# Router logits from gate columns in the attention operands, second normalisation on ScalarE

## The chip, the cores and the metric

The kernel runs on one core of a Trainium2 chip. The metric is the device time of one execution in microseconds (us); less is better. The engines are TensorE (PE), VectorE (DVE), ScalarE (ACT), GpSimd (POOL) and SyncE (SP, which starts transfers).

## What is computed

Two layers, each a gated cross-attention and a gated mixture of experts, on x of 4 x 1024 rows of 256 numbers, with a context of 77 rows of 192 per batch:

```python
x = x + tanh(g_xattn[0]) * xattn(layernorm(x), ctx)   # 16 heads of 64, softmax over 77 keys, @ Wo + bo
x = x + tanh(g_ffn[0]) * moe0(layernorm(x))
x = x + tanh(g_xattn[1]) * xattn(layernorm(x), ctx)
x = x + tanh(g_ffn[1]) * moe1(layernorm(x))
# moe0: scores = sigmoid(xf @ gate.T); best 2 of 8 by scores + expert_bias; relu(.)**2 experts, weight on the input
# moe1: logits = xt @ wg; best 2 of 8, softmax over the two; gelu experts, weight on the output
```

layernorm has no weights: (x - mean) / sqrt(var + 1e-5).

## The kernel before

A layer has three stages. **Preparation** makes, per batch, A = (Wq and the keys multiplied out, 256 x 1232 for 16 heads of 77 keys) and VW = (the values and Wo multiplied out, 1232 x 256 in 10 chunks of 128 rows). Both are kept as a high part, which ScalarE copies out of PSUM rounded to fp32r, and a low part, the remainder, which VectorE subtracts. TensorE makes A in four batches of six PSUM banks (line 563), then VW in four batches of five banks with two chunks each (line 579); ScalarE makes the high parts (787, 793), VectorE the low parts (960, 1186). In between, VectorE and GpSimd place the values in a padded tile (950, 1367). `PREP` counts these banks for the semaphores.

**Attention** goes over 32 tiles of 128 rows as a pipeline written out by hand. Every engine runs its own function `attention(s)` once a step, and in step s it works on several tiles at once: on tile s+2 (load, statistics, rstd, normalisation), s+1 (transposes of the normalised rows, high and low part), s (scores, maxima, exponentials), s-1 (division by the sum), s-2 (transposes of the probabilities, product with VW), s-3 (residual x1, second normalisation, logits), s-4 and s-5 (routing and scatter). Each engine works strictly in the order written. What a step does on each engine, as far as the change touches it:

- TensorE (lines 585 to 676): scores of head group 0 (products of three terms, lines 521 to 523); ranks (630, 631); transposes of probability chunks (597); transposes of xn1 (637); scores of groups 1 and 2; transposes of the last chunks; transposes of xn2 of tile s-3 (651); the attention product of tile s-2 into the PSUM bank YB, 10 chunks of three products with 256 columns (673), and in its middle, behind chunk 4, the logits of tile s-3 (659). Chunks 0 to 3, 4 to 7 and 8 to 9 wait for their low parts of the probabilities.
- VectorE (lines 975 to 1161), in this order: x1 = YB * gate + xr (1025); reciprocal of the sums (1043); statistics of x1 (1046, 1052); variance plus eps (1058); the first of three maxima (993); PTl, the low part of the probabilities, chunks 0 to 3 (983); EX times the reciprocals (1037); xn2 (1089); the slots of tile s-5 (1093); PTl, chunks 4 to 7; the expert numbers (1101); xTl (1109); the one-hot rows (1113); the second maximum; EX again; the third maximum; statistics of tile s+2 (1125, 1131); PTl, chunks 8 and 9; the rest of EX; variance plus eps of tile s+2 (1137); small routing instructions (1141 to 1154); xn1 of tile s+2 (1160).
- ScalarE (805 to 863): high parts of the probabilities (810) and of xn1 turned (835), 16 exponentials with their sums (822), in between the copy x2T of xn2 turned (843) and the read of the logits (853, with an exponential in layer 0; 855).
- GpSimd (1392 to 1416): rstd of tile s-3 (1397, a power of -0.5), the residual xr of tile s-2 plus bias (1401), rstd of tile s+2 (1406), and two scatters of tile s-5 (1414). Some late steps have remainders of expert weights (1389) too.
- SP (443 to 466): load of xin for tile s+3, which waits for xn1 of tile s+1 (446, 447); load of xr for tile s-2 (451); store of x1 of tile s-3 (455).

In the last steps of the stage the expert weights are loaded, split by ScalarE (801) and by VectorE and GpSimd (1171, 1389) into high and low parts. Then come tables of the tiles per expert and the **experts**, 71 tiles per layer, which the change does not touch but for one wait of SP.

## Time and profile before

| | us |
|---|---|
| median of the runs shown | 1365.58 |
| lowest run shown | 1362.07 |
| the profiled execution | 1358.32 |
| its span, first to last instruction | 1356.6 |
| TensorE busy | 1254.4 |
| VectorE busy | 1056.1 |
| ScalarE busy | 824.7 |
| GpSimd busy | 560.6 |

The profile is of one execution. All times in its rows are counted from the start of its span. "Busy" is the time in which at least one instruction of the engine was under way; instructions of one engine overlap, so the start of the next says more of what one cost than its own duration. In a timeline row the columns are start, duration, engine, line, operation, tile written and tiles read, shape, and, in brackets, the idle time before it and what ended that.

### The profile page before, as it was taken

What the parts mean: (1) busy time and instruction counts of PE and PEld (TensorE: products, weight loads), DVE (VectorE), ACT (ScalarE), POOL (GpSimd) and SP (SyncE); (2) the same over time, 40 slices, a digit from 0 to 9 for tenths busy, and PEclk for the clock granted to TensorE, in tenths of its full rate; (3) what the DMA queues carried; (4) which work ended last, traced back from release to release, by engine and by line L of the source; (5) the groups of instructions that cost most, each with busy time, mean ns of one, the idle gap of its engine ahead of it and who ended that gap; (6) DMA issues with size and microseconds to landing.
All of it is one profiled execution on the core that took longest, in us unless ns stands there. A gap on an engine that the chain in (4) does not pass through costs nothing.

```text
span 1356.6 us, 35235 instructions
## 1 busy us (share of the span) xinstructions
PE 1254.4 (92%) x8504; PEld 1137.2 (84%) x8505; DVE 1056.1 (78%) x3880; ACT 824.7 (61%) x3094; POOL 560.6 (41%) x586
## 2 busy tenths in 40 slices
PE   7989999999877999999998999999998569999997
PEld 6879999999765888888887898889887559999996
DVE  4769999999997666666666799999999856666664
ACT  3467777778753666666653777777777434444442
POOL 2403444444553244444461124343435624444444
PEclk9999999999888999999999999999998779999999
DMA  6101222124444344444440112121244324544443
GB/s 173 41 20 56 66 74 79 61 80 137 137 145 143 65 77 76 75 75 76 73 92 8 44 52 80 61 80 60 80 157 141 109 61 76 82 77 76 77 77 52
DMA packets 98206, 110.90 MB, mean 82 GB/s; under 512 B 11824, under 2 KB 88880, under 8 KB 98096
## 3 DMA queue, kind: packets, MB, share of 16 engines
q1 hardware_dynamic: 71504, 73.68, 18.4%
q0 software_dynamic: 26592, 35.93, 15.5%
q8 instruction: 48, 0.79, 0.3%
q14 instruction: 62, 0.51, 0.1%
HBM read 62.05 MB, written 47.51 MB: 81 GB/s over the span
## 4 chain that ended last, share of the span: by engine, by line
PE 48%; DVE 36%; issue 7%; POOL 3%; ACT 2%; DMA 1%; SPq 1%; POOLq 0%; DVEq 0%; ACTq 0%
PE SC L521 8%; PE SC L523 8%; PE SC L522 8%; DVE EX L1037 8%; PE PT L727 5%; DVE nmx L993 5%; DVE PTl L983 4%; PE SC L579 3%; DVE xn L1089 2%; PE MB L521 2%; PE MB L523 2%; PE MB L522 2%; POOL rstd L1406 2%; DVE x L1025 2%; PE PT L579 2%
## 5 line engine op out<-in xcount | busy, mean ns | idle before, releaser
L822 ACT ACTIVATE EX<-SC,nmx 128x77 f32<-128x77 f32 x1024 | 319.9, 347 | 51.1 <-DVE nmx L993 50.9
L822 ACT ACTIVATION_READ_ACCUMULATOR EX<-SC,nmx 128x1 f32 x1024 | 233.5, 228 | 0.0
L521 PE MATMUL YB<-VW,PTh 128*128 128x256 f32 x640 | 201.5, 315 | 3.4 <-DVE PTl L983 1.7
L522 PE MATMUL YB<-VW,PTh 128*128 128x256 f32 x640 | 184.8, 289 | 0.0
L523 PE MATMUL YB<-VW,PTl 128*128 128x256 f32 x640 | 184.5, 288 | 0.0
L1459 POOL DMA_INDIRECT x_between<-yt,spot x71 | 110.1, 1551 | 150.1 <-DMA x_between<-yt,spot 106.2
L1459 POOL DMA_INDIRECT out<-yt,spot x71 | 110.1, 1551 | 149.7 <-DMA out<-yt,spot 84.6
L1414 POOL DMA_INDIRECT expert_rows_in<-xn,slot x128 | 140.0, 1094 | 57.8 <-issue 28.9
L810 ACT ACTIVATE PTh<-PT 128x512 fp32r<-128x512 f32 (+1 forms) x192 | 103.1, 546 | 86.9 <-PE PT L597 86.9
L1406 POOL TENSOR_TENSOR rstd<-vre,neghalf 128x1 f32<-128x1 f32 x64 | 35.2, 550 | 278.4 <-DVE vre L1137 278.4
L521 PE MATMUL SC<-A,xTh 128*128 128x462 f32 (+1 forms) x384 | 141.4, 368 | 7.0 <-DVE xTl L1109 4.8
L521 PEld LDWEIGHTS YB<-VW,PTh 128*128 128x128 f32 x640 | 126.3, 197 | 11.5 <-DVE PTl L983 9.0
L522 PE MATMUL SC<-A,xTh 128*128 128x462 f32 (+1 forms) x384 | 134.8, 351 | 0.0
L523 PE MATMUL SC<-A,xTl 128*128 128x462 f32 (+1 forms) x384 | 134.7, 351 | 0.0
L522 PEld LDWEIGHTS YB<-VW,PTh 128*128 128x128 f32 x640 | 126.8, 198 | 0.0
L523 PEld LDWEIGHTS YB<-VW,PTl 128*128 128x128 f32 x640 | 126.1, 197 | 0.0
L521 PE MATMUL SC<-W,gTh 128*128 x284 | 124.8, 439 | 0.6 <-DVE gTl L1276 0.6
L1037 DVE TENSOR_TENSOR EX<-EX,rinv 128x539 f32<-128x539 f32 (+1 forms) x192 | 124.6, 649 | 0.0
L597 PE MATMUL PT<-ident,EX 128*128 128x128 f32 x640 | 102.4, 276 | 15.0 <-DVE PTl L983 15.0
L983 DVE TENSOR_TENSOR PTl<-PT,PTh 128x512 fp32r<-128x512 f32 (+1 forms) x192 | 112.1, 584 | 1.5 <-ACT PTh L810 1.2
L993 DVE TENSOR_REDUCE nmx<-SC 128x6 f32<-128x462 f32 (+1 forms) x192 | 109.9, 572 | 3.7 <-PE SC L523 3.4
L523 PE MATMUL SC<-W,gTl 128*128 x284 | 112.6, 397 | 0.0
(273 smaller groups left out, 3630.8 us busy)
## 6 DMA issues: line engine op xcount, KB each, us to landing
xgt<-expert_rows_in SPq DMA_DIRECT2D x142, 132.0 KB
Wraw<-in_up SPq DMA_DIRECT2D x16, 512.0 KB, 5.0
Wraw<-in_dn SPq DMA_DIRECT2D x16, 512.0 KB, 5.9
xin<-in_x SPq DMA_DIRECT2D x32, 128.0 KB, 2.1
xr<-in_x SPq DMA_DIRECT2D x32, 128.0 KB, 2.7
x_between<-x SPq DMA_DIRECT2D x32, 128.0 KB, 2.5
xin<-x_between SPq DMA_DIRECT2D x32, 128.0 KB, 2.1
xr<-x_between SPq DMA_DIRECT2D x32, 128.0 KB, 2.7
```

Source lines behind the costliest of these rows:

```text
L521: mm(ps, hi_w, hi_m, start=first, stop=False)
L522: mm(ps, hi_w, lo_m, start=False, stop=False)
L523: return mm(ps, lo_w, hi_m, start=False, stop=last)
L597: m = turn(PTB[g % 2][:, k * P:(k + 1) * P], EX[:, t.slot(2), c * P:(c + 1) * P], ident[:])
L727: m = turn(HT[t.slot(2)][:, c * P:(c + 1) * P], hh[:, t.slot(2), c * P:(c + 1) * P], ident[:])
L810: f(PTh[:, a:z, :].rearrange("p c n -> p (c n)"), PTB[g % 2][:, 0:(z - a) * P], ACT.Copy).then_inc(phi_d, 1)
L822: m = f(EX[:, q, h * NKEY:(h + 1) * NKEY], SC[g][:, k:k + NKEY], ACT.Exp, bias=nmx[:, q, h:h + 1], accum_out=esum[:, q, h:h + 1])
L983: v.tensor_tensor(PTl[:, a:z, :].rearrange("p c n -> p (c n)"), PTB[g % 2][:, 0:(z - a) * P], PTh[:, a:z, :].rearrange("p c n -> p (c n)") ...
L993: v.tensor_reduce(nmx[:, s.slot(2), a:z], SC[g][:, 0:(z - a) * NKEY].rearrange("p (h k) -> p h k", k=NKEY), AX.X, ALU.max, negate=True).th ...
L1037: v.tensor_tensor(e, e, rinv[:, r.slot(2), a:z].unsqueeze(2).broadcast_to([P, z - a, NKEY]), ALU.mult).then_inc(nrm_d, 1)
L1414: g.indirect_dma_start(out=xg, out_offset=bass.IndirectOffsetOnAxis(ap=slot[:, t.slot(4), k:k + 1], axis=0), in_=xn2[:, t.slot(4), :], in_ ...
L1459: g.indirect_dma_start(out=x, out_offset=bass.IndirectOffsetOnAxis(ap=spot[:, t.slot(4), :], axis=0), in_=yt[:, t.slot(4), :], in_offset=N ...
```

## The change

The logits of a row are (x1 - mean) * rstd times the gate matrix G. x1 is the sum of x, the gated attention output and the gated bias, so x1 G is the sum of three parts. The change takes these from products that are there already:

- **A gets 8 columns more** (1232 + 8, behind group 2): the gate matrix itself, high and low part. The scores of group 2 then also bring xn1 G for the tile. GpSimd makes std1 (the deviation of the row) and base1 = (column sums of G) * mean + (gated bias times G); VectorE's new from_x = std1 * xn1 G + base1 is x G plus bias.
- **VW gets 8 columns more** (256 + 8): the values times Wo G. The attention product brings them, and VectorE's new from_xy = gate * YB[256:264] + from_x is x1 G.
- VectorE's lg then subtracts mean * (sums of G). ScalarE applies rstd as the scale of its exponential (layer 0), or of the exponential of the difference (layer 1, which ranks lg without rstd).
- The transposes of xn2, the copy x2T and the logits products go. xn2 itself is made by ScalarE (an Identity with scale rstd and bias shift = -mean * rstd) at the end of its step, and only the scatter reads it.
- GpSimd adds eps to both variances, and makes shift, std1 and base1 (two instructions): six more small instructions a step.
- The first normalisation moves on VectorE: in step s, behind the statistics of x1, it makes xn1 of tile s+1, not of s+2 at the end of the step. Tile 0's is made at the end of the preparation.
- Preparation: TensorE turns bo (before A), multiplies G's sums and bo with G (`gate_sums`, after A of batch 0 in layer 0), turns Wo in two halves (`turn_wo`, after A of batches 1 and 2) and multiplies it with G (`wo_gate`, before VW); ScalarE copies the results. VW goes through all eight banks in 40 pieces of 264 columns instead of 20 of 512, and the loops of the stage are written out.
- SP's wait at the end of the experts is for the hidden rows instead of the products of the last tile. The layout of SBUF is adapted.

```diff
+                def gate_sums():
+                    pe.wait_ge(bo_c, 1)
+                    for k in range(LAYERS):
+                        for w in range(2):
+                            for c in range(KC):
+                                m = mm(YB[:, (2 * k + w) * E:(2 * k + w + 1) * E], ones[:] if w == 0 else boT[:, k, c],
+                                       gw_sb[:, k, c, :], start=(c == 0), stop=(c == KC - 1))
+                    m.then_inc(gs_mm, 1)
+                def turn_wo(part):
...
+                    for q in (2 * part, 2 * part + 1):
+                        for k in range(4):
+                            j, c = 2 * q + k // 2, k % 2
+                            m = turn((YB, MB)[q % 2][:, k * P:(k + 1) * P], wo_sb[:, j, c * P:(c + 1) * P], ident[:])
+                        m.then_inc(wo_t, 1)
+                def wo_gate():
+                    pe.wait_ge(wo_c, 4 * (l + 1))
+                    for j in range(PAIRS):
+                        for c in range(KC):
+                            m = mm(YB[:, j * E:(j + 1) * E], woT[:, j, c, :], gw_sb[:, l, c, :], start=(c == 0), stop=(c == KC - 1))
+                    m.then_inc(wg_mm, 1)
...
-                        cols = slice(HEADS[g][0] * NKEY, HEADS[g][1] * NKEY)
+                        cols = slice(HEADS[g][0] * NKEY, HEADS[g][1] * NKEY + (E if g == 2 else 0))
+                        if g == 2:
+                            wait(pe, zx_d, s.done(T0, less=1))
...
-                        for c in range(KC):
-                            m = turn(MB[:, D + c * P:D + (c + 1) * P], xn2[:, t.slot(4), c * P:(c + 1) * P], ident[:])
-                        m.then_inc(t2, 1)
...
-                            m = split3(YB[:, 0:D], PTh[:, c, :], PTl[:, c, :], hi_m, lo_m, c == 0, c == NCH - 1)
-                            if c == 4:
-                                logits()
+                            m = split3(YB[:, 0:DG], PTh[:, c, :], PTl[:, c, :], hi_m, lo_m, c == 0, c == NCH - 1)
...
-                        f(x2T[:], MB[:, D:2 * D], ACT.Copy).then_inc(x2t_d, 1)
...
                     exps(2)
+                    t = s.at(-3)
+                    if t.exists(NT):
+                        act.wait_ge(sh2, t.done(T0))
+                        wait(act, scat[t.slot(4)], t.at(-4).dmas(4, l * NT // 4, 2))
+                        f(xn2[:, t.slot(4), 0:D], x1[:, t.slot(2), :], ACT.Identity, scale=rstd[:, 1, t.slot(2):t.slot(2) + 1],
+                          bias=shift[:, t.slot(2):t.slot(2) + 1]).then_inc(xn2_d, 1)
...
+                        dve.wait_ge(zx_d, t.done(T0))
+                        v.scalar_tensor_tensor(out=from_xy[:, t.slot(2), :], in0=YB[:, D:DG], scalar=scale,
+                                               in1=from_x[:, t.slot(4), :], op0=ALU.mult, op1=ALU.add).then_inc(zy_d, 1)
...
                         v.bn_stats(bst[:, 1, t.slot(2), :], x1[:, t.slot(2), :]).then_inc(st2, 1)
+                    if s.c >= 0:
+                        first_norm(s.at(1))
...
-                        v.tensor_scalar(vre[:, 1, t.slot(2):t.slot(2) + 1], mv[:, 1, t.slot(2), 1:2], EPS, None,
-                                        ALU.add).then_inc(ve2, 1)
+                        v.scalar_tensor_tensor(out=lg[:, t.slot(2), :], in0=gc[:, l, l, :], scalar=mv[:, 1, t.slot(2), 0:1],
+                                               in1=from_xy[:, t.slot(2), :], op0=ALU.mult,
+                                               op1=ALU.subtract if l == 0 else ALU.add).then_inc(lg_d, 1)
...
-                        v.tensor_scalar(xn2[:, t.slot(4), 0:D], x1[:, t.slot(2), :], mv[:, 1, t.slot(2), 0:1],
-                                        rstd[:, 1, t.slot(2):t.slot(2) + 1], ALU.subtract, ALU.mult).then_inc(xn2_d, 1)
...
+                    if s.exists(NT):
+                        o = s.slot(4)
+                        dve.wait_ge(sc_mm, s.done(T0 * 3, 3))
...
+                        v.scalar_tensor_tensor(out=from_x[:, o, :], in0=SC[2][:, (HEADS[2][1] - HEADS[2][0]) * NKEY:][:, 0:E],
+                                               scalar=std1[:, o:o + 1], in1=base1[:, o, :], op0=ALU.mult,
+                                               op1=ALU.add).then_inc(zx_d, 1)
                     negmax(2)
...
+                        g.tensor_scalar(vre[:, 1, q:q + 1], mv[:, 1, q, 1:2], EPS, None, ALU.add).then_inc(ve2, 1)
...
+                        g.tensor_scalar(shift[:, q:q + 1], mv[:, 1, q, 0:1], rstd[:, 1, q:q + 1], -1.0,
+                                        ALU.mult, ALU.mult).then_inc(sh2, 1)
...
+                        g.tensor_scalar(vre[:, 0, q:q + 1], mv[:, 0, q, 1:2], EPS, None, ALU.add).then_inc(ve1, 1)
...
+                        g.tensor_tensor(std1[:, o:o + 1], vre[:, 0, q:q + 1], rstd[:, 0, q:q + 1], ALU.mult).then_inc(sd1, 1)
+                        g.tensor_scalar(base1[:, o, :], gc[:, l, 0, :], mv[:, 0, q, 0:1], None, ALU.mult).then_inc(zb_d, 1)
+                        pool.wait_ge(zb_d, 2 * t.done(T0) - 1)
+                        g.tensor_tensor(base1[:, o, :], base1[:, o, :], gc[:, l, 2, :], ALU.add).then_inc(zb_d, 1)
```

## Rows read from the trace of the kernel before

**Rows 1.** The page: the chain that ended last, by engine, share of the span.

```profile
PE 48%; DVE 36%; issue 7%; POOL 3%; ACT 2%; DMA 1%; SPq 1%; POOLq 0%; DVEq 0%; ACTq 0%
```

**Rows 2.** Busy time by stage: from:to length, engines, granted clock, DMA share, GB/s.

```profile
49.50:81.80 32.30, 29.84 (x138) 26.07 (x139) 20.22 (x57) 12.33 (x21) 3.74 (x17) 1.00 0.00 1
...
130.05:326.72 196.67, 195.66 (x1430) 181.12 (x1429) 193.07 (x778) 149.41 (x799) 87.19 (x106) 1.00 0.24 78
...
794.90:1007.30 212.40, 207.97 (x1498) 189.67 (x1497) 198.36 (x794) 158.72 (x861) 88.57 (x111) 1.00 0.24 80
```

**Rows 3.** Line 1025 in steady attention, layers 0 and 1: count, durations, first and last start.

```profile
L1025 DVE SCALAR_TENSOR_TENSOR x<-YB,tg,xr x22: 470/471/479, 130.1 to 326.7; 128x256 f32<-128x256 f32 x22
...
L1025 DVE SCALAR_TENSOR_TENSOR x<-YB,tg,xr x23: 470/471/484, 794.9 to 1007.3; 128x256 f32<-128x256 f32 x23
```

**Rows 4.** Timeline of VectorE, one tile of layer 0.

```profile
214.65 0.47 DVE L1025 SCALAR_TENSOR_TENSOR x<-YB,tg,xr 128x256 f32<-128x256 f32 x1
...
218.18 0.41 DVE L1089 TENSOR_SCALAR xn<-x,mv,rstd 128x256 f32<-128x256 f32 x1
218.50 0.69 DVE L1093 SCALAR_TENSOR_TENSOR slot<-xn,rt 128x2 uint32<-128x2 f32 x1
...
222.39 0.39 DVE L983 TENSOR_TENSOR PTl<-PT,PTh 128x256 fp32r<-128x256 f32 x1
...
223.39 0.22 DVE L1154 SCALAR_TENSOR_TENSOR xn<-rt,tg 128x2 f32<-128x2 f32 x1
...
224.12 0.47 DVE L1025 SCALAR_TENSOR_TENSOR x<-YB,tg,xr 128x256 f32<-128x256 f32 x1
```

**Rows 5.** Timeline of GpSimd, the same tile.

```profile
218.41 0.77 POOL L1401 TENSOR_TENSOR xr<-xr,tgbo 128x256 f32<-128x256 f32 x1 [1.11 <-DMA xr<-in_x]
223.15 0.55 POOL L1406 TENSOR_TENSOR rstd<-vre,neghalf 128x1 f32<-128x1 f32 x1 [3.97 <-DVE vre L1137]
```

**Rows 6.** Timeline of TensorE, the same tile.

```profile
215.98 0.38 PE L637 MATMUL XB<-ident,xn 128*128 128x128 f32 x2
...
218.97 0.38 PE L651 MATMUL MB<-ident,xn 128*128 128x128 f32 x2
219.10 0.36 PE L521 MATMUL YB<-VW,PTh 128*128 128x256 f32 x1
...
220.99 0.51 PE L659 MATMUL MB<-gw_sb,x2T 128*128 128x8 f32 x4
221.35 0.36 PE L521 MATMUL YB<-VW,PTh 128*128 128x256 f32 x1
...
222.83 0.39 PE L521 MATMUL YB<-VW,PTh 128*128 128x256 f32 x1 [0.17 <-DVE PTl L983]
...
223.53 0.28 PE L523 MATMUL YB<-VW,PTl 128*128 128x256 f32 x1
```

**Rows 7.** Timeline near the end of layer 1's attention, TensorE and VectorE.

```profile
1043.48 0.28 PE L523 MATMUL YB<-VW,PTl 128*128 128x256 f32 x1
...
1043.80 0.49 DVE L1025 SCALAR_TENSOR_TENSOR x<-YB,tg,xr 128x256 f32<-128x256 f32 x1 [0.51 <-PE YB L523]
```

**Rows 8.** Timeline of VectorE, one tile of layer 1.

```profile
818.10 0.82 DVE L1089 TENSOR_SCALAR xn<-x,mv,rstd 128x256 f32<-128x256 f32 x1
818.85 0.15 DVE L1093 SCALAR_TENSOR_TENSOR slot<-xn,rt 128x2 uint32<-128x2 f32 x1
...
823.71 0.47 DVE L1160 TENSOR_SCALAR xn<-xin,mv,rstd 128x256 f32<-128x256 f32 x1 [0.53 <-POOL rstd L1406]
```

**Rows 9.** Timeline of TensorE, the first VW products of layers 0 and 1.

```profile
49.51 2.86 PE L579 MATMUL SC<-wo_sb,VTZ 128*128 128x256 f32 x12 [3.04 <-DVE A L960]
...
714.38 1.99 PE L579 MATMUL SC<-wo_sb,VTZ 128*128 128x256 f32 x8 [2.35 <-DVE A L960]
```

**Rows 10.** Who waited for whom: total us, times, longest.

```profile
DVE x L1025 <- PE YB L523: 5.3, 4, 2.4
```

More of the change, by code:

```diff
@@ L257, in build @@
         ohr = sb("ohr", [P, 2, TOPK, E], F32, attn)
-        slot = sb("slot", [P, 4, TOPK], U32, attn)
+        std1 = sb("std1", [P, 4], F32, attn)
+        shift = sb("shift", [P, 2], F32, attn)
+        base1 = sb("base1", [P, 4, E], F32, attn)
+        from_x = sb("from_x", [P, 4, E], F32, attn)
+        from_xy = sb("from_xy", [P, 2, E], F32, attn)
+        lg = sb("lg", [P, 2, E], F32, attn)
         attn.close()
@@ new lines, in _ @@
+                wo_gate()
+                for b in range(B):
+                    if b == 0:
+                        pe.wait_ge(wg_d, l + 1)
+                    pe.wait_ge(vz_even, (l * B + b + 1) * PAIRS)
+                    pe.wait_ge(vz_odd, (l * B + b + 1) * PAIRS)
+                    for c in range(NCH):
+                        n = b * NCH + c
+                        if n < KC * 3:
+                            pe.wait_ge(prep_lo, L0 + (B - 1) * KC * 3 + n + 1)
+                        elif n >= len(BANKS):
+                            pe.wait_ge(prep_lo, L0 + PREP_A + n - len(BANKS) + 1)
+                        js = [j for j in range(PAIRS) if window(j)[0] <= c <= (j * PAIRK + PAIRK - 1) // P]
+                        for j in js:
+                            w = c - window(j)[0]
+                            m = mm(BANKS[n % len(BANKS)][:, 0:DG], VTZ[b % 2][:, j, w * P:(w + 1) * P],
+                                   wo_sb[:, j, :], start=(j == js[0]), stop=(j == js[-1]))
+                        m.then_inc(prep_mm, 1)
@@ L780, in _ @@
                     keys_and_values(l, range(0, KV, 2))
-                n = l * PREP
-                with act.Fori(0, B) as b:
+                if l == 0:
+                    act.wait_ge(bo_t, 1)
+                    f(boT[:].rearrange("p l c n -> p (l c n)"), MB[:], ACT.Copy).then_inc(bo_c, 1)
+                for b in range(B):
                     for k in range(KC * 3):
@@ L839, in attention @@
                     t = s.at(-3)
-                    if t.exists(NT):
-                        act.wait_ge(t2, t.done(T0))
-                        wait(act, lg_d, t.done(T0, less=1))
-                        f(x2T[:], MB[:, D:2 * D], ACT.Copy).then_inc(x2t_d, 1)
                     exps(1)
@@ L969, in _, with first_norm @@
                 low_a(B - 1)
-                n, h = n + B * KC * 3, h + B * KC * 3
+                n += PREP_A
                 T0, R0 = l * NT, l * NT // 2
                 scale = tg[:, l:l + 1]
+                def first_norm(n):
+                    if n.exists(NT):
+                        dve.wait_ge(rs1, n.done(T0))
+                        wait(dve, t1, n.done(T0, less=2))
+                        v.tensor_scalar(xn1[:, n.slot(2), :], xin[:, n.slot(2), :], mv[:, 0, n.slot(2), 0:1],
+                                        rstd[:, 0, n.slot(2):n.slot(2) + 1], ALU.subtract, ALU.mult).then_inc(xn1_d, 1)
                 def attention(s):
@@ L1051, in attention @@
                         gate(dve, "dve", st2, t.done(T0))
+                        wait(dve, sh2, t.done(T0, less=2))
                         v.bn_aggr(mv[:, 1, t.slot(2), :], bst[:, 1, t.slot(2), :]).then_inc(ag2, 1)
@@ L1063, in attention @@
                         else:
-                            gate(dve, "dve", z_d, ta.done(T0))
+                            gate(dve, "dve", lg_d, ta.done(T0))
                         v.max(top, score).then_inc(ra_d, 1)
@@ L1100, in attention @@
                         after_a(TOP[l] + 2)
+                        wait(dve, scat[ta.slot(4)], ta.at(-4).dmas(4, l * NT // 4, 2))
                         v.tensor_copy(meta_a[:, M_E:M_E + TOPK], i8[:, qa, 0:TOPK]).then_inc(ra_d, 1)
@@ L1130, in attention @@
                         gate(dve, "dve", st1, n.done(T0))
+                        wait(dve, zb_d, 2 * n.done(T0, less=2))
                         v.bn_aggr(mv[:, 0, n.slot(2), :], bst[:, 0, n.slot(2), :]).then_inc(ag1, 1)
@@ L1156, in attention @@
                                                op0=ALU.mult, op1=ALU.mult).then_inc(ra_d, 1)
-                    if n.exists(NT):
-                        dve.wait_ge(rs1, n.done(T0))
-                        wait(dve, t1, n.done(T0, less=2))
-                        v.tensor_scalar(xn1[:, n.slot(2), :], xin[:, n.slot(2), :], mv[:, 0, n.slot(2), 0:1],
-                                        rstd[:, 0, n.slot(2):n.slot(2) + 1], ALU.subtract, ALU.mult).then_inc(xn1_d, 1)
                     if isinstance(s.i, int):
```

235 lines of the change are left out of this document (129 added, 106 removed).

## The prediction, made before the changed kernel was built or timed

> **What bounds the kernel now.** I read the chain of waits by engine first [rows 1]: TensorE and VectorE carry 84% of it, so the end is set by these two, one after the other. The table by stage comes next [rows 2]. In the steady part of layer 0's attention (130.05 to 326.72) TensorE is busy for 195.66 us of 196.67 and VectorE for 193.07; ScalarE has 149.41 and GpSimd 87.19. In layer 1 (794.90 to 1007.30) it is 207.97 and 198.36 of 212.40. Two engines that are both full can't both be the bound, so the next view is the rhythm: the instruction that makes x1 runs once a tile, and its first and last start give (326.7-130.1)/21 = 9.36 us a tile in layer 0 and (1007.3-794.9)/22 = 9.65 in layer 1 [rows 3].
>
> The order of time inside one tile says who waits. On VectorE, layer 0 [rows 4], x1 starts at 214.65, the last probability remainder (PTl of chunks 8 and 9) at 222.39, and the next x1 at 224.12. TensorE has only one gap in this tile, 0.17 us at 222.83, and that is a wait for this PTl [rows 6]. TensorE's last attention product starts at 223.53; where x1 did wait for TensorE, it started 0.32 us after the start of that product (1043.48 to 1043.80) [rows 7]. So x1 could have begun at 223.85 and begins at 224.12: VectorE is the bound of the tile, with 0.27 us of slack on TensorE's side. The tile's last instruction before x1 is the normalisation of a coming tile (line 1160); in layer 1 it first waits 0.53 us for GpSimd's rstd [rows 8].
>
> A last part of VectorE's time is no work at all. At 218.41 GpSimd adds the bias to the residual (0.77 us), and VectorE's two-element slot instruction, started at 218.50, takes 0.69 [rows 4, 5]; undisturbed it takes 0.15 [rows 8]. So this addition costs VectorE 0.54 in that tile; in layer 1 it falls on xn2, which holds VectorE 0.75 (818.10 to 818.85) against 0.32 undisturbed (218.18 to 218.50), 0.43 lost [rows 4, 8].
>
> **The change on VectorE.** A tile loses xn2 (0.32 clean) and two variance additions, which GpSimd takes. It gains three instructions over 8 columns: from_xy behind x1, lg in the place of the second variance addition, and from_x ahead of the third maximum. The trace has none with these operands; nearest are two-element scalar_tensor_tensor instructions of 0.15 and 0.22 [rows 4, 8]. Since a start doesn't wait for the end of the one before, each costs between 0.07 (estimate, half of 0.15) and 0.22; I take 0.10. The first normalisation (0.32, same kind and size as xn2) moves from the end of a tile, behind PTl, to the beginning of the next, behind x1's statistics.
>
> This move decides. Its rstd is then an old one, so layer 1's 0.53 goes, and so do layer 0's smaller pauses. But the stretch from x1 to PTl gets longer: +0.32 (first normalisation) -0.32 (xn2) +0.10 +0.10 (from_xy, from_x) +0 (lg for the variance) = +0.20. Behind PTl, VectorE's remaining work shrinks from 1.73 (222.39 to 224.12 [rows 4]; taken for layer 1 too) to some 1.2. What is late next is TensorE: from PTl's start to the first product of chunk 8 takes 0.44, the six products 0.70 to the last start (+0.02 for 8 more columns), and 0.32 more to x1 [rows 6, 7]: 1.48. So the tile changes by +0.20 + 1.48 - 1.73 = -0.05, if the disturbance by the bias addition stays what it is. In layer 1, x1's statistics are followed by fewer small instructions, and first_norm fills part of a pause there too: I take -0.10.
>
> Does the disturbance stay? SP's load of xin is gated by the first normalisation, and the load of xr is behind it in SP's queue; both, and the store of x1 behind them, move some 1.5 us later in the tile (an estimate: x1 and the small ones behind it 1.0, then the normalisation's 0.47). So the bias addition moves from about 3.8 (218.41) to about 5 us behind x1, where a conversion, a one-hot comparison and a normalisation of EX stand between maxima and remainders read from PSUM. Either something is hit (0.43 to 0.54) or nothing is (0). The instructions that could be hit are as many as before, so I keep the loss; 0 stays as the low end.
>
> **On TensorE** a tile loses the two transposes (0.13, 218.97 to 219.10) and four logits instructions (0.36, 220.99 to 221.35) [rows 6], and gains 8 columns on 36 products, 288 columns. By the step between products (0.12 for 256 columns) that is about 0.13. Its own round comes to 9.47 - 0.17 - 0.13 - 0.36 + 0.13 = 8.9, below 9.4: it gains nothing by itself, and covers the rest. ScalarE loses one 256-column copy and gains one 256-column normalisation at the end of its tile; it is idle for a quarter of the stage [rows 2]. GpSimd gains six small instructions; at the 0.55 of rstd, the dearest small one [rows 5], that is 3.3 on top of 87.19/21 = 4.2, under 9.4. Both are hidden; the scatter, which now also waits for ScalarE's xn2, runs two tiles later.
>
> Steady part, 25 tiles a layer: -0.05x25 - 0.10x25 = -4. Ends of the range with the disturbance gone: -0.5x25 and -0.53x25 = -26; with three small instructions at 0.22 and a loss of 0.54 in both layers: about +13.
>
> **Preparation** gets longer. Before the first VW product TensorE waits 3.04 in layer 0 and 2.35 in layer 1 [rows 9]. Into layer 0 go 8 products of gate sums, 16 transposes of Wo, 16 products of Wo with the gate and a copy back. A logits product (two instructions) takes 0.18 in the stream [rows 6]; a transpose lies between 0.07 (0.13/2) and 0.19 (0.38/2), I take 0.12; copy with its two hand-overs 0.5. 8x0.18 + 16x0.12 + 16x0.18 + 0.5 = 6.7, less the 3.0 that the wait covers: +3.7. The transposes of bo fall into TensorE's wait for the last keys and values. In layer 1 the gate sums are absent and the first half of the transposes falls into a wait ahead of the third batch: 0.96 + 2.88 + 0.5 - 2.35 = +2.0. VW has 264 columns for 256: 3% of 29.84 [rows 2], +0.9 a layer. The first tile's normalisation now follows the last VW remainder, which is itself shorter: +0.2 a layer. Together +7.9. With products at twice that price it is +7 more; with cheaper transposes and more cover 3 less.
>
> **Tails.** x1 waited for TensorE four times, 5.3 us in all [rows 10], all in the tails, where TensorE waited for xn2: that can go, at most -5.3, and -1 from the shorter way to the last tile's logits. Against it, GpSimd's weight remainders come behind two more small instructions and hold VectorE later, and ScalarE's xn2 comes ahead of its weight conversion: some 0.5 in about six tiles a layer, +6. I take 0.
>
> **Sum:** -4 + 7.9 + 0 = +4. The profiled execution took 1358.32 (span 1356.6). The runs shown have a median of 1365.58; the profiled time and the two lower runs (1362.07, 1365.58) average 1362.0. I add 4 to that: 1366.
>
> **Rivals.** (B) The disturbance goes, because the later bias addition meets instructions that read PSUM, and the tails give their waits back: -4 - 22 + 7.9 - 5 = -23, 1339. For it: the maxima and remainders fill most of the stretch. Against: a conversion and a comparison stand in the middle.
>
> (C) Slower: the six new GpSimd instructions each hold up VectorE as the bias addition does. Three of them (the second variance, its shift, the first variance or its base) fall ahead of PTl, where the chain has no slack; at 0.22 each it is +0.66x50 = +33, with the preparation about 1399. It decides from any hold above some 0.1. Against it: rstd ran on GpSimd from 223.15 to 223.70, and VectorE's instruction of 223.39, which has two operands in SBUF, kept its 0.22 [rows 4, 5]. The Trainium skill (SBUF — State Buffer, section "SBUF: two separate sides") says that the port pair shared by GpSimd and VectorE is an exclusive lock, held for the whole instruction. By that rule C would hold; the slot row agrees with it, the rstd row doesn't, so it keeps a small chance.
>
> (D) Slower, but less: the first normalisation comes late for TensorE's transposes. It ends some 1.5 behind x1; TensorE reached them 1.33 behind x1 (215.98) while 0.27 ahead [rows 4, 6], so 1.6 when it is the bound. A delay of 0.8 uses up TensorE's 0.5 of slack (9.4 - 8.9) and adds 0.3: +15 and the preparation's 8, about 1385. Against it: rstd ended at 223.70, 0.42 ahead of x1 [rows 5], and is now needed 1.0 behind x1, which leaves 1.4 us for GpSimd's additional instructions.
>
> **Chances.** Forecast 0.64, B 0.15, C 0.08, D 0.13. About 2%, 27 us, can be told from no change by a measurement of this kernel. B is beyond it in two cases of five (0.06, and 0.01 from the forecast's edge): faster 0.07. C is, in most cases, and D seldom: slower 0.08. Same 0.85. The range leaves out the greater part of B and C: 1345 to 1388.
>
> **What would show it.** Right: 9.3 to 9.4 us a tile in layer 0, about 9.55 in layer 1; x1 waiting for the attention product in most tiles; the wait for rstd gone; the first VW products 3 to 4 and 2 us later. Wrong: tiles under 9.1 (B), VectorE instructions beside small GpSimd ones stretched (C), TensorE's transposes of xn1 waiting for VectorE (D), or a preparation that costs under 3 or over 15.

## The result, and the profile after

The changed kernel takes 1352.23 us (median of 9 runs, from 1350.36), the kernel before, run beside it, 1363.57. The ratio is 0.9932, with a 95% interval of 0.9915 to 0.9948: 9 us less, where 4 us more were forecast. It is too little for "faster by over 2%", and clearly not nothing. One run of each kernel (1548.94 and 2055.04 us) was in a slow state and is left out of the ratio. The profiled execution took 1351.28 us with a span of 1349.6, against 1358.32 and 1356.6.

The chain by engine, from the page after, has moved towards TensorE [rows 1], and the table by stage shows that no engine is full any more in the steady part [rows 2] (length, then busy time of PE, PEld, DVE, ACT and POOL):

```profile
PE 52%; DVE 31%; issue 9%; ACT 3%; DMA 2%; SPq 1%; POOL 1%; POOLq 1%; DVEq 0%; PEldq 0%; PEld 0%; ACTq 0%
```

```profile
135.15:325.03 189.88, 183.46 (x1303) 169.36 (x1302) 182.43 (x777) 156.05 (x801) 124.47 (x232) 1.00 0.25 81
806.53:1004.84 198.31, 183.38 (x1303) 169.34 (x1302) 181.38 (x756) 155.83 (x800) 120.18 (x232) 1.00 0.25 83
```

The first and last start of x1 (line 1090 after) give (325.0-135.2)/21 = 9.04 us a tile in layer 0 and (1004.8-796.8)/22 = 9.46 in layer 1, for 9.36 and 9.65 [rows 3]:

```profile
L1090 DVE SCALAR_TENSOR_TENSOR x<-YB,tg,xr x22: 483/484/485, 135.2 to 325.0; 128x256 f32<-128x256 f32 x22
...
L1090 DVE SCALAR_TENSOR_TENSOR x<-YB,tg,xr x23: 483/484/486, 796.8 to 1004.8; 128x256 f32<-128x256 f32 x23
```

The view of waits says who waits now [rows 10]: x1 waits for the last attention product 54 times of 64, not four.

```profile
DVE x L1090 <- PE YB L535: 32.3, 54, 1.4
```

One tile of layer 0, VectorE and GpSimd in one timeline [rows 4, 5]:

```profile
207.48 0.48 DVE L1090 SCALAR_TENSOR_TENSOR x<-YB,tg,xr 128x256 f32<-128x256 f32 x1 [0.32 <-PE YB L535]
...
210.81 0.85 POOL L1471 TENSOR_SCALAR vre<-mv 128x1 f32<-128x1 f32 x1
210.83 0.71 DVE L1105 TENSOR_TENSOR EX<-EX,rinv 128x539 f32<-128x539 f32 x1
...
212.55 0.17 DVE L1184 TENSOR_TENSOR oh<-iota,xn 128x16 f32<-128x16 f32 x1
212.64 0.63 DVE L1057 TENSOR_REDUCE nmx<-SC 128x6 f32<-128x462 f32 x1
212.66 0.73 POOL L1485 TENSOR_TENSOR xr<-xr,tgbo 128x256 f32<-128x256 f32 x1
213.19 0.78 DVE L1105 TENSOR_TENSOR EX<-EX,rinv 128x539 f32<-128x539 f32 x1
...
215.04 0.39 DVE L1047 TENSOR_TENSOR PTl<-PT,PTh 128x256 fp32r<-128x256 f32 x1
215.21 0.23 POOL L1491 TENSOR_SCALAR vre<-mv 128x1 f32<-128x1 f32 x1 [1.82 <-DVE mv L1211]
...
215.52 0.57 POOL L1493 TENSOR_TENSOR rstd<-vre,neghalf 128x1 f32<-128x1 f32 x1
215.57 0.17 DVE L1221 TENSOR_TENSOR ohw<-oh,ra 128x16 f32<-128x16 f32 x1
...
216.52 0.48 DVE L1090 SCALAR_TENSOR_TENSOR x<-YB,tg,xr 128x256 f32<-128x256 f32 x1 [0.32 <-PE YB L535]
```

and TensorE in the same tile [rows 6]:

```profile
214.89 0.28 PE L535 MATMUL YB<-VW,PTl 128*128 128x264 f32 x1
215.48 0.39 PE L533 MATMUL YB<-VW,PTh 128*128 128x264 f32 x1 [0.31 <-DVE PTl L1047]
...
216.20 0.28 PE L535 MATMUL YB<-VW,PTl 128*128 128x264 f32 x1
```

Two things are to be read here. From PTl (215.04) to x1 (216.52) it is 1.48 us: 0.44 to the first product, 0.72 to the last, 0.32 to x1. That is the chain of the forecast, and it is the bound. And the bias addition starts at 212.66, 5.18 us behind x1 (the forecast said about 5), at the same moment as VectorE's second maximum, which reads PSUM; the only thing it touches is the normalisation behind that, 0.78 instead of 0.71. It used to start some 3.1 behind x1 and to hold a VectorE instruction up by 0.43 to 0.55 in most tiles. In layer 0 the new place is the same in all 22 tiles. In layer 1 it starts at 4.89 in most tiles and stretches the one-hot comparison to 0.34 from 0.16. In five of the 22 it starts later, for three of them because the load of xr lands late, and one small instruction loses 0.5 to 0.6. In one more tile with a late load it meets nothing, and that tile takes 9.20.

Where the 7.0 us between the two profiled executions come from, by first starts in the two traces (A, VW: first product; scores: first of the stage; x1: of tiles 1, 26, 32):

| stretch | layer 0 | layer 1 | forecast, both |
|---|---|---|---|
| A to VW | +4.3 | +3.2 | +5.7 |
| VW to scores | +2.8 | +3.4 | +2.2 |
| scores to the first x1 | +1.9 | +1.6 | 0 |
| x1 of tile 1 to 26 | -8.0 | -5.3 | -4 |
| x1 of tile 26 to 32 | -2.3 | -5.9 | 0 |

The rest, -2.7, is -2.9 at the start of the program (A starts at 29.4 before and 26.5 after, and anywhere from 26.1 to 28.0 in the eleven profiles below, with either preparation), -1.1 in the experts of layer 0 and +1.3 in those of layer 1. So the preparation, with the fill of the pipeline, costs 17 us, not 8, and the attention gains 21.5, not 4.

### The profile page after: what moved, and what is told of

Same layout as the page of the kernel before. It is cut to its first block, busy times and chain, and to the rows that moved or that the text cites. A ratio compares the mean times of both kernels' runs of the same rounds, so it can differ in the third digit from the quotient of the medians.

```text
span 1349.6 us, 35180 instructions
## 1 busy us (share of the span) xinstructions
PE 1236.7 (92%) x8236; PEld 1124.5 (83%) x8237; DVE 1036.0 (77%) x3925; ACT 852.2 (63%) x3115; POOL 665.7 (49%) x970
## 4 chain that ended last, share of the span: by engine, by line
PE 52%; DVE 31%; issue 9%; ACT 3%; DMA 2%; SPq 1%; POOL 1%; POOLq 1%; DVEq 0%; PEldq 0%; PEld 0%; ACTq 0%
PE SC L533 8%; PE SC L535 8%; PE SC L534 8%; DVE PTl L1047 7%; PE PT L762 5%; DVE EX L1105 4%; DVE nmx L1057 3%; PE YB L533 2%; PE MB L535 2%; PE MB L533 2%; PE MB L534 2%; PE SC L636 2%; ACT EX L867 2%; PE YB L535 2%; PE YB L534 2%
## 5 line engine op out<-in xcount | busy, mean ns | idle before, releaser
L533 PE MATMUL YB<-VW,PTh 128*128 128x264 f32 x640 | 197.4, 308 | 33.9 <-DVE PTl L1047 33.9
L534 PE MATMUL YB<-VW,PTh 128*128 128x264 f32 x640 | 185.5, 290 | 0.0
L535 PE MATMUL YB<-VW,PTl 128*128 128x264 f32 x640 | 184.9, 289 | 0.0
L1508 POOL DMA_INDIRECT expert_rows_in<-xn,slot x128 | 136.6, 1067 | 64.1 <-issue 44.6
L533 PEld LDWEIGHTS YB<-VW,PTh 128*128 128x128 f32 x640 | 124.2, 194 | 46.3 <-DVE PTl L1047 46.2
L533 PE MATMUL SC<-A,xTh 128*128 128x462 f32 (+1 forms) x384 | 143.7, 374 | 2.6 <-DVE xTl L1180 2.1
L534 PE MATMUL SC<-A,xTh 128*128 128x462 f32 (+1 forms) x384 | 137.6, 358 | 0.0
L535 PE MATMUL SC<-A,xTl 128*128 128x462 f32 (+1 forms) x384 | 137.5, 358 | 0.0
L533 PE MATMUL SC<-W,gTh 128*128 x284 | 124.3, 438 | 0.6 <-DVE gTl L1348 0.6
L534 PEld LDWEIGHTS YB<-VW,PTh 128*128 128x128 f32 x640 | 124.4, 194 | 0.0
L1105 DVE TENSOR_TENSOR EX<-EX,rinv 128x539 f32<-128x539 f32 (+1 forms) x192 | 114.1, 594 | 0.0
L534 PE MATMUL SC<-W,gTh 128*128 x284 | 112.2, 395 | 0.0
```

The source lines that it names most:

```text
L533: mm(ps, hi_w, hi_m, start=first, stop=False)
L534: mm(ps, hi_w, lo_m, start=False, stop=False)
L535: return mm(ps, lo_w, hi_m, start=False, stop=last)
L1105: v.tensor_tensor(e, e, rinv[:, r.slot(2), a:z].unsqueeze(2).broadcast_to([P, z - a, NKEY]), ALU.mult).then_inc(nrm_d, 1)
L1508: g.indirect_dma_start(out=xg, out_offset=bass.IndirectOffsetOnAxis(ap=slot[:, t.slot(4), k:k + 1], axis=0), in_=xn2[:, t.slot(4), :], in_ ...
```

## The experiments

Two theories stood against each other at first. **P (place):** the addition's hold on VectorE is gone because of where it now starts. **T (TensorE):** TensorE lost 0.49 us of instructions a tile and gained 0.13; the gain of 0.32 a tile is those 0.36, and TensorE was the bound all along. The numbers agree so well that only experiments could part them. In the table, "place" is the median start of the addition in us behind x1; tiles are from the fourth to the 26th x1 of a layer; ratios are to the kernel before that ran beside each, with 95% intervals.

| kernel | us | ratio | tile, layer 0 / 1 | place, layer 0 / 1 |
|---|---|---|---|---|
| before | 1363.57 | 1 | 9.36 / 9.65 | 3.07 / 3.10 |
| after | 1352.23 | 0.9932 (0.9915 to 0.9948) | 9.04 / 9.46 | 5.18 / 4.89 |
| before, addition cut | 1342.02 | 0.9859 (0.9823 to 0.9894) | 9.04 / 9.28 | - |
| after, addition cut | 1340.88 | 0.9839 (0.9812 to 0.9866) | 8.97 / 9.19 | - |
| after, norm at the end | 1346.83 | 0.9869 (0.9838 to 0.9900) | 8.86 / 9.51 | 5.00 / 5.02 |
| after, addition early | 1370.32 | 1.0052 (1.0033 to 1.0071) | 9.51 / 9.71 | 3.31 / 3.31 |
| before, addition late | 1353.23 | 0.9937 (0.9913 to 0.9960) | 9.18 / 9.49 | 5.16 / 5.50 |
| after, addition late | 1356.08 | 0.9944 (0.9926 to 0.9961) | 9.17 / 9.45 | 5.29 / 5.53 |
| after, norm at the end, late | 1340.26 | 0.9830 (0.9798 to 0.9862) | 8.97 / 9.22 | 5.10 / 5.35 |
| after, gate products moved | 1356.16 | 0.9944 (0.9920 to 0.9968) | 9.05 / 9.47 | 5.18 / 4.89 |
| before, addition in a PSUM run | 1336.55 | 0.9805 (0.9775 to 0.9834) | 9.04 / 9.34 | 4.34 / 4.45 |
| after, addition in a PSUM run | 1341.70 | 0.9847 (0.9820 to 0.9875) | 9.01 / 9.29 | 4.83 / 4.55 |
| the same, norm at the end | 1327.84 | 0.9743 (0.9713 to 0.9773) | 8.76 / 9.09 | 4.61 / 4.68 |

**1 and 2. The addition cut to one column, in both kernels**, which leaves the rest of the bias out of x1.

```diff
-g.tensor_tensor(xr[:, t.slot(2), :], xr[:, t.slot(2), :], tgbo[:, l, :], ALU.add).then_inc(xb_d, 1)
+g.tensor_tensor(xr[:, t.slot(2), 0:1], xr[:, t.slot(2), 0:1], tgbo[:, l, 0:1], ALU.add).then_inc(xb_d, 1)
```

> The kernel before, with GpSimd's bias addition cut to 1 of its 256 columns (so x1 lacks most of the bias). Theory P (place): in the kernel before this addition holds VectorE up by 0.43 to 0.55 us in most tiles, and the change moved it to a place where it holds nothing. Then it goes here too, and TensorE's own round is next: 9.15 to 9.25 us a tile in layer 0 (as in the four tiles of the kernel before whose addition came more than 4 us behind x1), 9.3 to 9.45 in layer 1, 9 to 13 us less in all. Rival T (TensorE): the gain of 0.33 us a tile is the 0.36 us of transposes and logits that TensorE lost, because TensorE bounded the tile all along. Then nothing changes here: 9.37 and 9.65, within 2 us.

> The kernel after, with GpSimd's bias addition cut to 1 of its 256 columns (so x1 lacks most of the bias). Theory P: the addition costs almost nothing any more, 0.08 us a tile in layer 0 (one normalisation of EX stretched by that) and 0.3 to 0.5 in four tiles of layer 1; 2 to 4 us less in all, tiles of 8.97 and 9.38. Rival T: no change, as for theory P within 3 us. Rival S (the disturbance stays and is only hidden in other instructions): 0.4 us a tile less, 8.65 and 9.0, some 20 us in all.

Before: 9.04 and 9.28, shorter than expected in both layers, and 1.4% (19 us) less in all, for 9 to 13. T falls: with all its transposes and logits in place TensorE allows 9.04, so it did not set the 9.36. (The four tiles with a late addition, from which 9.15 was taken, had not been free of it, below.) But in layer 0 TensorE is the next bound, at 9.04. Its products in that profile follow each other every 0.12 us into chunk 8 too, in 21 of 22 tiles; in the profile of before that step is 0.14 to 0.45 in all tiles but one. One tile of the kernel before with the addition cut:

```profile
209.64 0.28 PE L523 MATMUL YB<-VW,PTl 128*128 128x256 f32 x1
209.76 0.28 PE L521 MATMUL YB<-VW,PTh 128*128 128x256 f32 x1
```

VectorE waits a little there for the high part of the probabilities (0.06 in 20 tiles). In layer 1 VectorE still is the bound, with its wait of 0.53 for rstd. After: 8.97 in layer 0, as expected; 9.19 in layer 1, where the addition still cost 0.27 a tile, more than expected; in all 13 us less by the ratios, where 2 to 4 were expected. So the addition cost 0.32 and 0.37 a tile before and costs 0.07 and 0.27 now. And without it the change is worth 9.04 - 8.97 = 0.07 and 9.28 - 9.19 = 0.09 a tile: the forecast had 0.05 and 0.10.

**3. The addition put back to its old time, in the kernel after.**

```diff
 # SP: the load of xr now ahead of that of xin; GpSimd, first thing in a step:
+pool.wait_ge(xr_ld[t.slot(2)], t.dmas(2, R0))
+g.tensor_tensor(xr[:, t.slot(2), :], xr[:, t.slot(2), :], tgbo[:, l, :], ALU.add).then_inc(xb_d, 1)
```

> The kernel after, with SP's load of xr ahead of that of xin, and GpSimd's bias addition as the first instruction of its step, so that it starts behind the scatters, some 3.3 us behind x1 instead of 5.2, beside VectorE's first normalisation of EX. Theory P: VectorE loses 0.43 to 0.69 us there in nearly every tile: 9.4 to 9.6 us a tile in layer 0, 9.75 to 9.9 in layer 1, 18 to 28 us more than after, slower than before. Rival T: TensorE has 0.31 and 0.97 us of room a tile; the time rises by at most 0.2 a tile in layer 0 and not at all in layer 1, under 5 us. Rival S: the addition costs as much in either place, no change.

Theory P: 9.51 and 9.71, 16 us more than after, a little under the expected 18, and 0.5% slower than before. The rows of VectorE and GpSimd show a lock that works both ways:

```profile
216.11 1.35 POOL L1470 TENSOR_TENSOR xr<-xr,tgbo 128x256 f32<-128x256 f32 x1
216.15 0.71 DVE L1105 TENSOR_TENSOR EX<-EX,rinv 128x539 f32<-128x539 f32 x1
216.77 0.72 DVE L1163 SCALAR_TENSOR_TENSOR slot<-xn,rt 128x2 uint32<-128x2 f32 x1
217.41 0.68 DVE L1047 TENSOR_TENSOR PTl<-PT,PTh 128x512 fp32r<-128x512 f32 x1
```

The normalisation keeps its 0.71, although its record begins 0.04 behind that of the addition, and the addition is held until it ends (1.35 instead of 0.73); then the addition runs and the slots, a two-element instruction, take 0.72 instead of 0.15.

**4. The first normalisation back at the end of the step.** It tests the other reason of the forecast ("This move decides").

```diff
-if s.c >= 0:
-    first_norm(s.at(1))
...
+first_norm(n)
```

> The kernel after, with the first normalisation back at the end of VectorE's step (of tile s+2, behind the routing), all else as after. Theory P with the chain x1, PTl of chunks 8 and 9, six products, x1 as the bound: the stretch from x1 to PTl loses 0.32, and what VectorE has to do behind PTl grows from 1.16 to 1.48, just what the products take. Tiles of 8.72 to 8.85 in layer 0 and 9.06 to 9.2 in layer 1, the two waits of TensorE for normalised rows in the first steps gone (2 us a layer): 14 to 20 us less than after. Rival N (the move of the normalisation is what gained, as the forecast had it: its rstd is fresh again at the end of the step): VectorE waits up to 0.5 us for rstd, no gain in layer 0 and up to 0.3 a tile lost in layer 1: 0 to 10 us more than after. Rival T: TensorE's round unchanged, no change.

In layer 0 0.18 a tile is gained, a little less than the expected 0.19 to 0.32, in layer 1 nothing (9.51); 8 to 9 us less than after by the ratios, where 14 to 20 were expected. The fill is shorter than before (20.1 us from the first scores to x1, for 20.9). VectorE does wait for the fresh rstd, 0.34 us in layer 1, but not on the path: x1 there comes 1.48 behind PTl all the same. What ate the gain is the addition, shifted to 5.02 behind x1, on the one-hot comparison:

```profile
889.45 0.41 DVE L1178 TENSOR_TENSOR xTl<-XB,xTh 128x256 fp32r<-128x256 f32 x1
889.67 0.73 POOL L1483 TENSOR_TENSOR xr<-xr,tgbo 128x256 f32<-128x256 f32 x1
889.78 0.66 DVE L1182 TENSOR_TENSOR oh<-iota,xn 128x16 f32<-128x16 f32 x1
890.36 0.63 DVE L1057 TENSOR_REDUCE nmx<-SC 128x6 f32<-128x462 f32 x1
```

xTl, which has one operand in PSUM, keeps its 0.41 beside it; the one-hot comparison, with both in SBUF, takes 0.66 instead of 0.16.

**5 to 7. The addition later by one wait**, in the kernel before, after, and after with the normalisation at the end.

```diff
 pool.wait_ge(xr_ld[t.slot(2)], t.dmas(2, R0))
+if s.at(1).exists(NT):
+    pool.wait_ge(xlo_d, s.at(1).done(T0))
```

> The kernel before, complete, with one edit: GpSimd's bias addition also waits for the low part of the coming tile's normalised row (xTl), so that it starts some 5 us behind x1, beside VectorE's second maximum, which reads PSUM. Theory P (only VectorE instructions with all their operands in SBUF are held up by the addition, so its place decides): 9.05 to 9.15 us a tile in layer 0, 9.3 to 9.4 in layer 1, 11 to 16 us less than before, as much as the whole change gained. Rival Q (the addition costs VectorE its 0.3 to 0.5 wherever it stands, and the change gained in another way): 9.36 and 9.65. Rival W (the wait makes GpSimd late for rstd and scatters): tiles over 9.5.

> The kernel after, complete, with the same wait in front of GpSimd's bias addition. Theory P: nothing changes in layer 0 (the addition stands at 5.18 us behind x1 already, 9.04 a tile); in layer 1 it moves from 4.9 to 5.4, past the one-hot comparison, and the tile goes from 9.46 to 9.25 to 9.3: 3 to 6 us less than after. Rival D (in layer 1 the late landing of the load places the addition): no change in layer 1, 9.46.

> The kernel after, complete, with both edits: the first normalisation at the end of VectorE's step, and the bias addition behind xTl. Theory P with the chain x1, PTl, six products, x1: layer 0 stays at 8.8 to 8.9; in layer 1 the one-hot comparison is no longer held (0.66 instead of 0.16 in the run with the first edit alone), and the tile goes from 9.51 to 8.95 to 9.1: 10 to 14 us less than with the first edit alone, 1332 to 1338 us where after has 1352. Rival N (with the normalisation at the end, VectorE's wait for the fresh rstd is the bound in layer 1): the tile stays over 9.3, and VectorE waits 0.5 or more for rstd.

In the kernel before, this one line brings as much as the whole change (0.9937 against 0.9932). The tiles are not quite as short as expected, in none of the three: 0.73 us do not fit beside a maximum that takes 0.55 to the next start, and the rest falls on the normalisation behind it, 0.91 instead of 0.71. The kernel before with the wait:

```profile
217.99 0.63 DVE L993 TENSOR_REDUCE nmx<-SC 128x6 f32<-128x462 f32 x1
218.14 0.73 POOL L1403 TENSOR_TENSOR xr<-xr,tgbo 128x256 f32<-128x256 f32 x1 [2.50 <-DVE xTl L1109]
218.54 0.91 DVE L1037 TENSOR_TENSOR EX<-EX,rinv 128x539 f32<-128x539 f32 x1
```

In the kernel after, the wait moves the addition from 5.18 to 5.29 in layer 0, and most tiles take 9.15 to 9.17 instead of 9.04; in layer 1 it frees the one-hot comparison and hits the normalisation, and nothing is won. The tile with the late wait and the normalisation at the end, expected at 8.8 to 8.9 and 8.95 to 9.1, came to 8.97 and 9.22 for the same reason.

**8 to 10. A run of PSUM readers that is long enough.** The conversion goes ahead of PTl of chunks 4 to 7 and the one-hot comparison behind the maximum, so that PTl, xTl and maximum follow each other for 1.5 us. In the kernel before, the addition waits for the conversion; in the kernel after, GpSimd's shift goes behind the addition.

```diff
-probs_low(1)
...
 v.tensor_copy(meta_a[:, M_E:M_E + TOPK], i8[:, qa, 0:TOPK]).then_inc(ra_d, 1)
...
+probs_low(1)
...
 v.tensor_tensor(xTl[:, u.slot(2), :], ...).then_inc(xlo_d, 1)
-v.tensor_tensor(oh[:, qa], ..., ALU.is_equal).then_inc(ra_d, 1)
 negmax(1)
+v.tensor_tensor(oh[:, qa], ..., ALU.is_equal).then_inc(ra_d, 1)
```

> The kernel before, complete, nothing of the change in it: on VectorE the two small conversions stand ahead of PTl of chunks 4 to 7 and the one-hot comparison behind the second maximum, so that PTl, xTl and the maximum, which all read PSUM, follow each other for 1.5 us; GpSimd's bias addition (0.73 us) waits for the conversion and falls into this run. Theory P: the addition then holds nothing, and the tiles are those of the kernel before without it, 9.04 to 9.12 in layer 0 and 9.28 to 9.38 in layer 1: 1341 to 1348 us where before has 1361, better than the kernel after. Rival Q (VectorE loses 0.1 to 0.2 beside any place that is free in a tile): 9.18 and 9.49 as with the first late place, 1352.

> The kernel after, complete, with the same order on VectorE and GpSimd's shift behind its bias addition, which then starts at about 4.8 us behind x1, inside the run of PTl, xTl and maximum. Theory P: the tiles of the kernel after without the addition, 8.97 to 9.0 in layer 0 and 9.19 to 9.3 in layer 1 (late loads of xr in a few tiles): 5 to 9 us less than after. Rival Q: 9.04 and 9.46, no change.

> The same as the kernel after with that order, and the first normalisation at the end of VectorE's step besides. Theory P with the chain x1, PTl, six products, x1: x1 to PTl takes 7.25 in layer 0 and 7.45 in layer 1, and 1.48 more: 8.73 to 8.8 and 8.93 to 9.05; 1326 to 1333 us. In layer 0 TensorE then has no idle time left in a tile. Rival T (TensorE's own round is longer than 8.73) or N (the fresh rstd is waited for): over 8.9 in layer 0 or over 9.2 in layer 1, 1338 us or more.

The kernel before, with nothing of the change in it, then takes 1336.55 us, better than the kernel after and than the expected 1341 to 1348. Its tile is that without the addition in layer 0, 9.04, which is TensorE's own round (the step into chunk 8 is 0.12 in all 22 tiles); in layer 1 it is 9.34, for 9.28. One tile of it:

```profile
214.17 0.16 DVE L1100 CAST xn<-i 128x2 f32<-128x2 uint32 x1
214.24 0.68 DVE L983 TENSOR_TENSOR PTl<-PT,PTh 128x512 fp32r<-128x512 f32 x1
214.47 0.73 POOL L1404 TENSOR_TENSOR xr<-xr,tgbo 128x256 f32<-128x256 f32 x1 [1.69 <-DVE xn L1100]
214.84 0.41 DVE L1109 TENSOR_TENSOR xTl<-XB,xTh 128x256 fp32r<-128x256 f32 x1
215.17 0.63 DVE L993 TENSOR_REDUCE nmx<-SC 128x6 f32<-128x462 f32 x1
215.72 0.17 DVE L1115 TENSOR_TENSOR oh<-iota,xn 128x16 f32<-128x16 f32 x1
```

Every duration is an undisturbed one. The edit moves instructions of VectorE as well as the addition; no run parts the two. The kernel after with the same order takes 1341.70: with the addition out of the way in both, the change is 5 us slower (0.9847 - 0.9805 = 0.4%; the intervals overlap a little, so the size is rough). In the profiles its preparation and fill cost 15 us and its attention gains 8.4. With the normalisation at the end besides, it takes 1327.84 us, the best of all; so without this one move the change gains 0.6% over the kernel before with the same order (0.9743 against 0.9805, the intervals just apart). The tile of layer 0, 8.76, is the chain again: x1 to PTl 7.28, PTl to x1 1.49. TensorE is not full even here, as its step into chunk 8 is 0.29 instead of 0.12:

```profile
217.58 0.28 PE L535 MATMUL YB<-VW,PTl 128*128 128x264 f32 x1
217.87 0.39 PE L533 MATMUL YB<-VW,PTh 128*128 128x264 f32 x1
```

The view shows no idle time there, because the modelled end of a product (0.28) reaches to the start of the next. The kernel before could not follow to 8.76, as its TensorE needs 9.04. The tile of layer 1, 9.09, is a little over the expected 8.93 to 9.05.

**11. The products of Wo and the gate in the middle of A.** The stretch from VW to the scores grew by 2.8 and 3.4, where 1.1 a layer was forecast. The windows after show why (the number behind the five busy times is the granted clock):

```profile
50.85:52.90 2.05, 2.05 (x6) 1.61 (x7) 0.77 (x5) 0.39 (x1) 0.00 (x0) 0.60 0.00 0
52.90:54.87 1.97, 1.97 (x6) 1.53 (x5) 0.43 (x1) 0.39 (x1) 0.00 (x0) 0.55 0.00 0
...
712.25:716.80 4.55, 4.55 (x10) 3.53 (x11) 0.87 (x2) 0.78 (x2) 0.00 (x0) 0.50 0.00 0
```

The first ten instructions of VW run for the most part at about 1.2 GHz, the lower of the clock's two levels, and take 4.0 and 4.6 us; at full clock they take 2.3 (experiment below, 54.30 to 56.63). Before them TensorE had made 32 instructions of 8 columns, in 3.6 us in layer 0, without a pause, and then waited 0.31. In the profile of before it had waited 3.04 us at that point in layer 0, and VW began at full clock:

```profile
49.51:53.93 4.42, 4.42 (x21) 3.90 (x22) 3.78 (x14) 1.19 (x2) 0.00 (x0) 1.00 0.00 0
```

```diff
                         m.then_inc(prep_mm, 1)
+                        if b == B - 1 and n == 2:
+                            wo_gate()
...
-                wo_gate()
```

> The kernel after, complete, with the products of Wo and the gate (32 instructions of 8 columns, 3.6 us) in the middle of the last batch of A instead of between A and VW. Theory K (clock): TensorE's granted clock falls behind these narrow products, to 0.5 to 0.6 in the first 4 us of VW. Then it falls behind them here too: the second half of A's last batch (2.1 us at full clock) shows 0.5 to 0.6, VW begins at 1.00, and its first six pieces take 2.2 us instead of 4.0 and 4.5. The wait for the low parts of A returns in front of VW, 1 to 3 us; in all -3 to +3 us. Rival L (the clock falls because of the step from A to VW, the wait for ScalarE's copy or the time since the start): the first pieces of VW stay at 0.5 to 0.6, and the wait comes on top, +2 to +5 us.

```profile
50.00:52.00 2.00, 2.00 (x10) 2.00 (x10) 0.07 (x1) 0.53 (x1) 0.00 (x0) 0.50 0.00 0
...
54.30:56.50 2.20, 2.20 (x10) 1.91 (x11) 1.89 (x11) 0.78 (x2) 0.00 (x0) 1.00 0.40 123
```

Theory K: the low clock follows the narrow products, now into the rest of A, and VW begins at 1.00. Nothing is gained (0.9944): A's last part pays instead. The other profiles limit what this says. With the 32 products ahead of VW, its first ten instructions take 3.4 to 4.6 us in 15 of 16 cases (eight kernels, two layers) and 2.33 in one (layer 0 of the kernel with the norm at the end and the late addition). With the preparation of before they take 2.26 in layer 1 in all four profiles, but in layer 0, behind the same wait of 3.04, 3.95, 3.17 and 3.94 in three of the four; the fourth is the one shown. So layer 1 fits theory K, and in layer 0 much of the +2.8 is the luck of that one profile: against the three others it is +1.1, what was forecast.

## Why the prediction was wrong, point by point

**The step that failed** is "Does the disturbance stay? ... The instructions that could be hit are as many as before, so I keep the loss". The move of the addition was forecast, its new place too (about 5 us behind x1; 5.18 measured). The forecast named the readers of PSUM at that place, and rival B rests on them, but it counted the instructions that can be hit and did not set the 0.73 us against the time between them: a maximum that reads PSUM covers 0.55 of it. The loss went from 0.32 to 0.07 a tile in layer 0 and from 0.37 to 0.27 in layer 1, shown by the two kernels without the addition; the term of -4 for the steady part became -13.3. The Trainium skill (SBUF — State Buffer, section "SBUF: two separate sides") gives the condition that the forecast left out when it took from there only that the port pair is an exclusive lock: it lies between a GpSimd instruction and a VectorE instruction in a two-port mode, or, where the GpSimd instruction reads SBUF, one with two inputs in SBUF, and whichever starts first has it to its end. The traces agree for the addition, but for who was first by the record (last section): comparison 0.66 for 0.16, slots 0.72 for 0.15, the addition itself 1.35 for 0.73, xTl and maximum untouched.

This step alone does not turn the sign. Against the forecast of +4 the steady part gained 9.3 us more and the tails 8.2 more, the preparation and the fill cost 9.3 more, and -2.7 lies outside the changed stages: +4 - 9.3 - 8.2 + 9.3 - 2.7 = -7. The tails are the other term that failed, "I take 0"; what made them shorter is open (below).

The trace of before held the answer. In the tile that begins at 233.47 the load landed late, the addition fell beside the second maximum, and the tile took 242.63 - 233.47 = 9.16 us instead of 9.35:

```profile
238.40 0.16 DVE L1113 TENSOR_TENSOR oh<-iota,xn 128x16 f32<-128x16 f32 x1
238.48 0.63 DVE L993 TENSOR_REDUCE nmx<-SC 128x6 f32<-128x462 f32 x1
238.65 0.74 POOL L1401 TENSOR_TENSOR xr<-xr,tgbo 128x256 f32<-128x256 f32 x1 [2.53 <-DMA xr<-in_x]
239.03 0.94 DVE L1037 TENSOR_TENSOR EX<-EX,rinv 128x539 f32<-128x539 f32 x1
```

Another late one, in the tile that begins at 149.08, fell on the one-hot comparison (0.63), and that tile took 9.39.

**Why it moved** was only half right. The later loads were named; but after the change the addition starts with no wait before it in layer 0, so what sets its time there is GpSimd's own queue: the scatters, then vre (held to 0.85 by VectorE's normalisation), rstd and shift, which the change put ahead of it.

**Right, or nearly:** x1 to PTl was to grow by 0.20 and grows by 0.17 (7.31 to 7.48 and 7.54 to 7.71, without the addition); PTl to x1 falls from 1.73 to 1.48 and is set by the products; the tile without the addition gains 0.07 and 0.09 for 0.05 and 0.10. In layer 0 the 0.07 is partly luck, because without the addition the kernel before is held by TensorE, at 9.04, and not by VectorE. "This move decides" was right as to the chain and wrong as to its sense: moving the normalisation to the front costs 0.25 and 0.20 a tile on that chain (9.01 to 8.76 and 9.29 to 9.09), which the best version takes back. TensorE's own round was put at 8.9, by taking the one visible gap (0.17) off 9.47. That leaves 9.3 for the kernel before, which needs 9.04: the gaps of the view leave out what a modelled end hides. By the steps between starts, 0.59 and 0.23 behind PTl in the tile above for 0.12 each elsewhere, the round after is about 9.04 - 0.58 = 8.5 (an estimate). So "it gains nothing by itself" holds only while the addition holds VectorE up.

**Mis-sized:** A to VW at 5.7, measured 7.5; VW to the scores at 2.2, measured 6.2, the difference the low clock (in layer 0 with the reserve of experiment 11). **Missed:** 3.5 us in the fill, rival D's mechanism in a place where it was not looked for. While the pipeline fills, TensorE's transposes wait for the normalised row, 2.00 us at 94.89 and 1.05 at 101.77; in the kernel before these waits were 0.76 and 0.40, and with the normalisation at the end of the step they are 0.89 and 0.60. The mean granted clock of the fill differs as well, 0.92 before, 0.86 after and 1.00 with the normalisation at the end, so the 3.5 is not all waiting. The tails (x1 of tile 26 to 32) gained 8.2 where 0 was taken. In the kernel before they fall from 68.8 and 70.7 us to 67.2 and 68.7 without the addition and to 65.8 and 65.6 with the addition in its run, so part of the gain needs nothing of the change. The clock differs here too (in layer 1's tail 0.88 before, 0.89 after, 0.95 with the addition in its run); what makes the rest stays open.

**The rivals.** By the forecast's own sign, a tile under 9.1, B is what happened in the attention, at two thirds of its size (-21.5 where it had -31 with its tails), with a preparation twice as long on top. C did not: beside the new small GpSimd instructions no VectorE instruction is longer (above: rstd at 215.52, the product at 215.57 with its usual 0.17). D holds in the fill only.

## What to carry to other kernels

When a GpSimd instruction on SBUF and VectorE's stream share a tight loop, look up for each place in the loop which VectorE instructions have all their operands in SBUF, and put the GpSimd instruction beside a run of PSUM readers at least as long as itself: here moving three small instructions and adding one wait gave 2.0%, almost three times what the change gave. When a change gains what one of its parts should have cost, cut the suspected disturbance out of both kernels: the pair shows in two runs what belongs to the change and what to a shift in time. And before keeping a loss as "as likely as before", look in the trace for tiles in which chance already moved the instruction.

## What the hardware showed that I had not expected

The lock holds GpSimd as well as VectorE: a one-column vre takes 0.85 us beside VectorE's normalisation and 0.23 elsewhere, and the addition 1.35 for 0.73. A shift of 0.11 us in the start of one GpSimd instruction changed nearly every tile of a layer from 9.04 to 9.15 (9.17 on the mean). Recorded starts tell who was first only to about 0.1 us: the normalisation EX keeps 0.70 where it starts 0.08 behind the addition (807.84 and 807.76, kernel before with the late addition) and takes 1.22 where it starts 0.09 behind (827.16 and 827.07, kernel before); and once it takes 1.39 though it starts 0.07 ahead (133.01 and 133.08, kernel before). GpSimd's one-column power, 0.57 us long, holds nothing of VectorE's, although both read SBUF: the product at 215.57 has two inputs there, and by the rule of the Trainium skill (SBUF — State Buffer, section "SBUF: two separate sides") it would have stood until 216.09. It took its usual 0.17; the measurement decides, for instructions as small as this. And 32 instructions of 8 columns, with TensorE busy all the time, were followed by up to 4.6 us at or near half of the full clock in whichever stage came next, in 17 of 18 cases with the moved products counted in; behind a wait of 3.04 us the same place showed 1.00 in one profile and 0.57, 0.71 and 0.57 in three, so what decides after a wait stays open.
